# Moving the transposes of the key-value sums and four projection tiles in a batch's schedule

**Profiler page.** One profiled execution on the slowest core, in us unless ns is written; L12 is line 12 of the kernel. 1 busy time (PEld: TensorE's weight loads), 2 busy tenths in 40 slices (PEclk: granted clock), 3 DMA queues, 4 the chain that ended last, 5 costly groups with the idle time before them and its releaser, 6 DMA issues. The chain is left out here.

```text
span 1792.0 us, 31892 instructions
## 1 busy us (share of the span) xinstructions
PE 1635.3 (91%) x12212; PEld 1169.2 (65%) x12212; DVE 1210.9 (68%) x1815; ACT 1152.0 (64%) x1510; POOL 690.9 (39%) x641
## 2 busy tenths in 40 slices
PE   4999989998998999999899999987489999999996
PEld 3756766675675666567567656754358777787784
DVE  4577666666765766665676667569767777777774
ACT  2687776776676778667677776766136555565564
POOL 3033105203411420340242044004448777877786
PEclk9999999999999999999999999999789999999998
DMA  4100202200210220120022022001331222222201
GB/s 157 49 21 4 72 1 72 71 1 9 81 54 1 72 72 1 35 88 22 1 72 71 1 72 71 25 1 47 99 104 51 86 77 77 88 70 77 71 36 59
DMA packets 49102, 95.87 MB, mean 54 GB/s; under 512 B 3472, under 2 KB 3792, under 8 KB 48976
## 3 DMA queue, kind: packets, MB, share of 16 engines
q1 hardware_dynamic: 38864, 76.29, 13.6%
q10 hardware_dynamic: 10112, 17.69, 2.7%
HBM read 60.38 MB, written 33.59 MB: 52 GB/s over the span
## 5 line engine op out<-in xcount | busy, mean ns | idle before, releaser
L713 DVE SCALAR_TENSOR_TENSOR feat<-feat,phases 128x1024 f32<-128x1024 f32 x256 | 301.1, 1218 | 209.8 <-ACT feat L610 209.7
L610 ACT ACTIVATE feat<-phases 128x1024 f32<-128x1024 f32 x256 | 248.6, 1024 | 157.7 <-PE phases L469 95.3
L617 ACT ACTIVATE feat<-feat 128x1024 f32<-128x1024 f32 x256 | 272.0, 1063 | 60.6 <-DVE feat L713 52.0
L371 POOL TENSOR_TENSOR xt_hi<-xt_raw,zero 128x512 fp32r<-128x512 f32 x60 | 72.3, 1235 | 534.8 <-PE bank L460 525.9
L623 ACT ACTIVATE feat<-feat 128x1024 f32<-128x1024 f32 x256 | 256.7, 1048 | 12.4 <-DVE feat L720 12.3
L720 DVE TENSOR_SCALAR feat<-feat 128x1024 int32<-128x1024 int32 x256 | 204.0, 799 | 48.2 <-ACT feat L617 47.9
L384 POOL TENSOR_TENSOR res<-res,bo_all 128x512 f32<-128x512 f32 x64 | 78.0, 1243 | 180.0 <-DMA res<-x 179.8
L556 PE MATMUL kv_sum<-feat,kv_cols 128*32 128x512 f32 x1024 | 126.6, 613 | 8.3 <-ACT feat L623 8.3
L530 PE MATMUL kv_sum<-feat,v 128*32 128x256 f32 x2048 | 124.1, 383 | 7.8 <-DVE v L733 7.8
L458 PE MATMUL bank<-xt_hi,win_hi 128*128 128x512 f32 x256 | 109.3, 427 | 19.4 <-POOL xt_lo L375 19.4
L1073 PE MATMUL bank<-wf_hi,back_hi 128*128 128x512 f32 x256 | 109.2, 427 | 3.5 <-DVE back_lo L1211 3.5
(11 more groups left out here) (196 smaller groups left out, 4088.6 us busy)
## 6 DMA issues: line engine op xcount, KB each, us to landing
normed<-res SPq DMA_DIRECT2D x32, 513.0 KB, 4.5
xt_raw<-xT SPq DMA_DIRECT2D x16, 1024.0 KB, 6.5
res<-x SPq DMA_DIRECT2D x32, 512.0 KB, 4.3
xs<-normed SPq DMA_DIRECT2D x24, 513.0 KB, 4.0
out<-xs ACTq DMA_DIRECT2D x24, 512.0 KB, 2.8
feat<-normed SPq DMA_DIRECT2D x8, 513.0 KB, 3.8
out<-feat ACTq DMA_DIRECT2D x8, 512.0 KB, 2.8
xt_raw<-ctx SPq DMA_DIRECT2D x8, 256.0 KB, 3.7
```

The costliest lines, as they stand in the source:

```text
L610: act.activation(feat[2 * (w % 2) + p][:, 0, :], phases[:, 2 * p:2 * p + 2, :].rearrange("p h n -> p (h n)"), ACT.Identity, bias=ROUND).th ...
L617: act.activation(f[:, 1, :], f[:, 0, :], ACT.Sin, scale=-TWO_PI).then_inc(sin_done, 1)
L713: dve.scalar_tensor_tensor(f[:, 0, :], f[:, 0, :], ROUND, phases[:, 2 * p:2 * p + 2, :].rearrange("p h n -> p (h n)"), ALU.subtract, ALU.s ...
```

**Old kernel.**

| | before |
|---|---|
| median of three runs | 1795.09 us |
| the profiled execution's own time | 1793.82 us |
| its span | 1792.0 us |
| TensorE (PE) busy | 1635.3 us, 91% |
| VectorE (DVE) busy | 1210.9 us, 68% |
| ScalarE (ACT) busy | 1152.0 us, 64% |
| GpSimd (POOL) busy | 690.9 us, 39% |
| mean granted TensorE clock | 0.965 |

**Reference program.**

```python
def _fourier_kernel(x, proj_mat):
    p = jnp.einsum('blhd,dm->blhm', x, proj_mat) / math.sqrt(D_HEAD)
    return jnp.concatenate([jnp.cos(p), jnp.sin(p)], axis=-1) / math.sqrt(D_KMAP)
...
q_prime = _fourier_kernel(q, proj_mat)
k_prime = _fourier_kernel(k, proj_mat)
kv = jnp.einsum('blhm,blhd->bhmd', k_prime, v)
out = jnp.einsum('blhm,bhmd->blhd', q_prime, kv)
out = out.reshape(Bv, Lv, D_MODEL)
return out @ Wo.T + bo
...
x = _layernorm(x + _L0_attn_ref(...), axis=-1)
```

**Patch.** The transposes of the key-value sums go to the end of their slots (pair 8: behind the key-value product; pair 9: behind the output product), the four projection tiles of the later half go from pairs 7, 8, 9 and 10 to pairs 3, 6, 7 and 9, and the moments of that half (`stats(1)`) go from pair 10 to the end of pair 9.

```diff
-        3: [sin(3), K(1, 1), cos(3), kv(2)],
+        3: [sin(3), K(1, 1), cos(3), W(1, 0), kv(2)],
         4: [sin(4), K(1, 2), cos(4), V(1, 2), kv(3)],
         5: [sin(5), K(1, 3), cos(5), V(1, 3), kv(4)],
-        6: [sin(6), Q(0, 0), cos(6), kv(5)],
-        7: [sin(7), Q(0, 1), cos(7), save(0), W(1, 0), kv(6)],
-        8: [sin(8), Q(0, 2), cos(8), turned(0), W(1, 1), kv(7), save(1)],
-        9: [sin(9), Q(0, 3), turned(1), cos(9), W(1, 2), out(8)],
-        10: [sin(10), Q(1, 0), cos(10), W(1, 3), stats(1), out(9)],
+        6: [sin(6), Q(0, 0), cos(6), W(1, 1), kv(5)],
+        7: [sin(7), Q(0, 1), cos(7), save(0), W(1, 2), kv(6)],
+        8: [sin(8), Q(0, 2), cos(8), kv(7), turned(0), save(1)],
+        9: [sin(9), Q(0, 3), cos(9), W(1, 3), out(8), turned(1), stats(1)],
+        10: [sin(10), Q(1, 0), cos(10), out(9)],
```

**Forecast.** TensorE, busy 91% of the span, was taken to bound the kernel. Two waits and two slow tiles lose 9.1 us a batch, 64 us in seven batches; with 3 us allowed back that gave 1734 us, range 1722 to 1752.

**Outcome.** New time over old: 0.9654, so faster.

The kernel with the change took 1734.31 us (median of four runs, 1731.71 to 1741.32), beside 1796.76 us for the kernel before on the same chip: a ratio of 0.9654, 95% interval 0.9632 to 0.9675. The prediction was 1734 us, 1722 to 1752.

The account below looks back on a forecast made before the run.

Parts of the forecast that it names:

- TensorE bounds the loop, so what is taken from its chain comes off the time: Looped batches: TensorE, busy 91% of the span, is the bounding engine, and the path's loss lies all on it.
- the sum of two waits and two slow tiles: Pairs 8 and 9, per batch: 2.64 + 3.39 + (4.50 - 2.90) + (4.40 - 2.90) = 9.1 us lost.
- The wait is for the bank: Pairs 8 and 9: tile needs query product's bank, with 0.6 us cover; TensorE stands for 2.64 and 3.39 us.
- Behind the change each bank has over 4 us of other work before its next use: Pairs 8 and 9: transposes follow key-value product, or projection tile and output product, giving each bank over 4 us.
- The wait is paid twice, once standing and once in the clock: Pairs 8 and 9: after standing, granted clock falls to 0.62 and 0.63; tiles take 4.50 and 4.40 us, not 2.90.
- Seven batches gain, 64 us: Seven looped batches lose 9.1 us each, 64 us; the first batch has no such tiles and gains nothing.
- 3 us come back, because pair 10 without its tile is short and delays a later bank: Pair 10: without its tile it becomes shorter than ScalarE's work and may delay a later bank; 3 us allowed back.
- The tile in pair 3 might wait for its residual rows: Pair 3: if VectorE stood for late residual rows, say 11 us a batch, about 1808 us; slower given 0.01.

**Why the prediction was right.**

The prediction was 1734 us, 1722 to 1752, and the kernel took 1734.31 us. That the two agree to a microsecond is luck: single runs lay between 1731.71 and 1741.32 us. The mechanism is not.

The main cause: in two pairs of each looped batch a projection tile needed the bank of the query product just ahead of it, with only 0.6 us of transposes to cover the emptying of that bank. TensorE stood for 2.64 and 3.39 us, and then, in 13 of the 14 tiles, ran most of the tile at the lower of its two clock levels (a granted clock of 0.62 over the tile's stretch), so that a tile of 2.85 us took 4.5 us. Moving nothing but the transposes behind the next products gave 1733.68 us beside 1793.52 us, a ratio of 0.9670, where the whole change had 0.9654 (1734.31 beside 1796.76 us).

The prediction's steps, one by one:

- **TensorE bounds the loop, so what is taken from its chain comes off the time.** Right. A turn of the loop went from 153.8 to 144.3 us, 9.4 us less, where the sum of two waits and two slow tiles gave 9.1 us.
- **The wait is for the bank.** Right, and it scales with the cover. With the tile itself put between query product and transposes the transposes waited 0.32 and 1.07 us, as the bank's release less the tile's 2.9 us foretold; a turn was 7.8 us shorter (1743.3 us in all).
- **Behind the change each bank has over 4 us of other work before its next use.** Wrong for pair 8. There the next query product takes the bank after 3.35 us of key-value product, transposes and phases. The bank was empty after 3.10 us, so no wait came of it, but only 0.25 us was to spare. In pair 9 there were 4.71 us of work, and 0.69 us to spare.
- **The wait is paid twice, once standing and once in the clock.** Right. With the wait filled by repeated transposes the tile started no earlier, but the clock stayed at 1.00 and a turn was 2.8 us shorter (1776.64 us in all), beside 3.1 us in the sum. So about a third of the gain is clock and two thirds are waiting. The Trainium skill, on the page "TensorE: Matmul & The Clock Gate", section "A second HAM failure mode: psum-queue depth-cycling", describes a kernel that loses throughput to the clock because TensorE idles briefly between groups of matmuls that cycle through PSUM banks; this trace agrees, with 0.62 behind a wait of 2.64 us, where a tile without the wait ran at 1.00.
- **Seven batches gain, 64 us.** Nearly right. Over all 14 tiles of the trace before, the waits add up to 41.4 us and what the tiles took beyond 2.85 us to 21.4 us, 62.8 us in all; the medians differ by 62.5 us and the profiled spans by 60. The last turn holds less than the others: its tile in pair 8 ran at the full clock, and pair 9 waited 2.64 us in place of 3.39.
- **3 us come back, because pair 10 without its tile is short and delays a later bank.** The size was about right and the place wrong. In the loop ScalarE does run without a gap behind pair 10, but no new wait of TensorE came of it. What came back there lies in the last turn, where VectorE also prepares the next part's weights in pairs 11 and 12: from the last of the five turns measured to the first transpose of the next part the kernel took 267.3 us before (1034.69 to 1302.0) and 254.4 us after (985.93 to 1240.3), 12.9 us less. The three waits in that stretch (3.39, 2.63 and 2.64), what its three tiles took beyond 2.85 us (3.5 in all) and one tile fewer (2.85) make 15.0 us. So about 2 us came back, and most of it is TensorE's wait for VectorE's work in pairs 11 and 12, which grew from 2.8 to 4.4 us. The parts behind the attention, which were not touched, took 1.7 us more (490.0 and 491.7). Sums as small as these are within what single executions differ by.
- **The tile in pair 3 might wait for its residual rows.** It did not happen: no new wait of VectorE or TensorE appears at that tile. VectorE came to it at 648.12 us, and the rows were ready at 626.7 us.

What the change did beside that, the tiles' new pairs, is no part of the gain that the times show. With the tiles moved and the transposes left behind the query products the kernel took 1777.45 us: with no tile behind its transposes pair 8 was cured, while the tile in pair 9 stood for 4.39 us, longer than before.

**What to carry to other kernels.**

With two banks in turn, a product needs the bank of two steps back, so the work in between is the only cover: put the long products there and the short ones (transposes) where two long ones surround them. Measure how long a bank takes to come free; it can be much more than the instructions that empty it. Before the change these took 0.67 us on ScalarE and 0.74 us on VectorE, but pair 8's bank came free 3.2 us after its product, since ScalarE was still at the pair's sine and came to it 1.7 us late (713.91 to 715.61). Price a stall of TensorE by its wait and by the granted clock of the work right behind it; here the second was half as much again. A pair made shorter on one engine brings the next pair to the slower engine sooner, and can lengthen a wait there, so move the step that is short of cover before moving the load.

**What the runs showed of the hardware that was not expected.**

Repeated transposes, which compute nothing new, kept the granted clock at 1.00 through nearly all of the 3.2 and 4.0 us between query product and tile, most of which TensorE had stood before. They made an unchanged schedule faster: 1776.64 beside 1793.52 us, with 44 transposes more in each batch.

The clock's answer to a gap differed sharply, but the length of the wait alone doesn't tell it. Behind waits of 0.32 and 1.07 us it stayed at 1.00. Of the 14 tiles of the kernel before that stood for 2.63 to 3.39 us, 13 took 4.30 to 4.55 us, with 0.62 and 0.63 over the two tiles' stretches shown; with the tiles moved and the transposes left, a wait of 4.39 us gave 0.67. But the fourteenth, in pair 8 of the last turn, stood for 2.63 us as well, and ran at 1.00 in 2.98 us (the timeline of TensorE, then the window of that tile):

```profile
1179.12 0.51 PE L458 MATMUL bank<-wo_hi,fold 128*128 128x512 f32 x1 [2.63 <-DVE stack_lo L726]
```

```profile
1179.10:1182.10 3.00, 2.98 (x12) 1.00 0.03 5
```

What set it apart is not shown. Nor does the fall always come while TensorE stands: in the tile at 717.15 us the first matmul still took 0.50 us, as one does at the full clock (711.01), and the third to the ninth took 0.63 us each, where 0.39 to 0.40 is the full clock's.

Pair 9's wait was longer than pair 8's by what VectorE's two instructions ahead of the bank (L720) took: 2.57 us together in the turn shown, while GpSimd split the next half, and in the last turn 1.8 us from the start of the one to the end of the other, 0.69 us each; that turn has no split, and its wait was 2.64 us as in pair 8. That the split slows them is likely by these rows, but no run tested it. The rows, from VectorE's timelines:

```profile
728.07 2.57 DVE L720 TENSOR_SCALAR feat<-feat 128x1024 int32<-128x1024 int32 x2
...
1188.47 0.69 DVE L720 TENSOR_SCALAR feat<-feat 128x1024 int32<-128x1024 int32 x1
1189.60 0.69 DVE L720 TENSOR_SCALAR feat<-feat 128x1024 int32<-128x1024 int32 x1 [0.44 <-ACT feat L617]
```
